# Values of an attention head projected transposed, turned in 32x32 blocks and moved by DMA

## What was changed

Values are projected like keys and queries: the weights are stationary and x is the moving operand, six matmuls of 512 keys for a bank, four banks for a head, with the feature on the partitions. VectorE turns such a bank in 32x32 blocks out of PSUM (`values_turn`), and four DMAs for each bank (`move_values`) bring the blocks into `v_raw`, from which ScalarE and GpSimd make the high and the low part, in two pieces for a head instead of four. The order of the keys is then that of the exponentials, and the projection of the keys takes its columns in order. The eight sums of ScalarE and VectorE go. ScalarE makes the high parts of the weights (`part_high`, `wo_high`) which GpSimd made; the raw weights of the keys share a buffer with those of the output, and the loads are ordered anew. In the first head the first three banks are turned into a free part of `prob`.

```diff
-        v_sum = sb("v_sum", [P, T, D])
-        w_raw = sb("w_raw", [P, 3, C, D])
+        v_raw = sb("v_raw", [P, 4, T, BLK])
+        v_turned = sb("v_turned", [P, 512])
+        w_raw = sb("w_raw", [P, 2, C, D])
...
+        part_raw = (w_raw[:, 0], wo_raw.rearrange("p (c d) -> p c d", c=C), w_raw[:, 1])
+        early_turned = [prob[:, E_RING - 1, j * 512:(j + 1) * 512] for j in range(3)]
...
+            def move_values(j, src, moved):
+                for i in range(4):
+                    sp.dma_start(v_raw[j * BLK:(j + 1) * BLK, i].rearrange("p b d -> p (b d)"),
+                                 src[i * BLK:(i + 1) * BLK, :]).then_inc(moved, 16)
...
             load_part(2, 1)
+            for j in range(3):
+                sp.wait_ge(s_vt, j + 1)
+                move_values(j, early_turned[j], s_vfirst)
...
-                    if p == 3 and left >= 1:
+                    if p == 4 and left >= 1:
                         sp.wait_ge(s_wo, count(1, h, 1))
-                    if p == 4 and left >= 2:
-                        sp.wait_ge(s_wsp[1], count(1, h, 2))
                     if p == 6 and left >= 2:
                         sp.wait_ge(s_wsp[0], count(1, h, 2))
+                    if p == 7 and left >= 1:
+                        sp.wait_ge(s_wsp[1], count(1, h, 2))
                     move(h, p, 3)
                     if p == 2 and left >= 2:
                         load_part(2, count(1, h, 2))
-                    if p == 3 and left >= 1:
-                        load_wo(count(1, h, 1))
-                    if p == 4 and left >= 2:
-                        load_part(1, count(1, h, 2))
+                    if p == 4 and left >= 1:
+                        load_part(1, count(1, h, 1))
                     if p == 6 and left >= 2:
                         load_part(0, count(1, h, 2))
+                    if p == 7 and left >= 1:
+                        load_wo(count(1, h, 1))
+                    if left >= 1 and p in (2, 4, 6, 7):
+                        j = (2, 4, 6, 7).index(p)
+                        sp.wait_ge(s_vt, count(4, h, 4 + j + 1))
+                        move_values(j, v_turned, s_vmv)
+            sp.wait_ge(s_vt, 4)
+            move_values(3, v_turned, s_vmv)
...
         @block.tensor
         def _(pe):
             def keys(bank):
-                dst = ps_s[:, bank, :].rearrange("p (b k) -> p b k", k=BLK)
+                dst = ps_s[:, bank, :]
                 n = 0
                 for c in range(C):
                     for w, x in ((0, xt_hi), (0, xt_lo), (1, xt_hi)):
-                        col = x[:, c, :].rearrange("p (b j k) -> p j b k", j=4, k=BLK)[:, bank]
-                        last = nc.tensor.matmul(dst, w_sp[:, 1, c, w, :], col, start=(n == 0), stop=(n == 3 * C - 1))
+                        last = nc.tensor.matmul(dst, w_sp[:, 1, c, w, :], x[:, c, bank * 512:(bank + 1) * 512], start=(n == 0), stop=(n == 3 * C - 1))
                         n += 1
                 last.then_inc(s_kproj, 1)
...
-            def values(dst, g):
-                for n in range(2):
-                    kb = 2 * g + n
-                    out = dst[:, n * 2 * D:(n + 1) * 2 * D]
-                    for c in range(C):
-                        nc.tensor.matmul(out.rearrange("p (a d) -> p a d", d=D), xt_hi[:, c, kb * P:(kb + 1) * P], w_sp[:, 2, c, :, :],
-                                         start=(c == 0), stop=(c == C - 1), skip_group_check=True)
-                        last = nc.tensor.matmul(out[:, 0:D], xt_lo[:, c, kb * P:(kb + 1) * P], w_sp[:, 2, c, 0, :],
-                                                start=False, stop=(c == C - 1), skip_group_check=True)
+            def values(dst, j):
+                n = 0
+                for c in range(C):
+                    for w, x in ((0, xt_hi), (0, xt_lo), (1, xt_hi)):
+                        last = nc.tensor.matmul(dst, w_sp[:, 2, c, w, :], x[:, c, j * 512:(j + 1) * 512],
+                                                start=(n == 0), stop=(n == 3 * C - 1))
+                        n += 1
                 last.then_inc(s_val, 1)
             def logits(t, half):
@@ -413,19 +432,18 @@
...
                     if t == 0:
-                        pe.wait_ge(s_vsum, count(8, h, 5))
-                        values(ps_v[0], 6)
-                    if t == 1:
-                        pe.wait_ge(s_vsum, count(8, h, 6))
-                        values(ps_v[1], 7)
+                        pe.wait_ge(s_vt, count(4, h, 2))
+                        values(ps_v[1], 3)
                     if t == 2:
-                        pe.wait_ge(s_vsum, count(8, h, 7))
+                        pe.wait_ge(s_vt, count(4, h, 3))
                         queries(ps_v[0], 1)
                     if t == 4:
-                        pe.wait_ge(s_vsum, count(8, h, 8))
+                        pe.wait_ge(s_vt, count(4, h, 4))
                         queries(ps_v[1], 2)
                     if t == 8:
-                        if final:
-                            pe.wait_ge(s_qlo, count(4, h, 2))
-                        else:
-                            pe.wait_ge(s_vsum, count(8, h, 8 + 1))
-                        queries(ps_v[0], 3)
+                        pe.wait_ge(s_qlo, count(4, h, 3))
+                        queries(ps_v[1], 3)
                     if not final:
-                        if t == 7:
-                            pe.wait_ge(s_qlo, count(4, h, 3))
-                            values(ps_v[1], 1)
-                        if t == 9:
-                            pe.wait_ge(s_vsum, count(8, h, 8 + 2))
-                            values(ps_v[1], 2)
                         if t == 10:
-                            pe.wait_ge(s_qlo, count(4, h, 4))
-                            values(ps_v[0], 3)
+                            pe.wait_ge(s_vt, count(4, h, 4 + 1))
+                            values(ps_v[0], 1)
                         if t == 12:
                             pe.wait_ge(s_wsp[0], count(1, h, 2))
-                            pe.wait_ge(s_vsum, count(8, h, 8 + 3))
+                            pe.wait_ge(s_qlo, count(4, h, 4))
                             queries(ps_v[1], 0)
-                        if t == 13:
-                            pe.wait_ge(s_vsum, count(8, h, 8 + 4))
-                            values(ps_v[0], 4)
                         if t == 14:
-                            pe.wait_ge(s_qlo, count(4, h, 4 + 1))
-                            values(ps_v[1], 5)
+                            pe.wait_ge(s_vt, count(4, h, 4 + 2))
+                            values(ps_v[0], 2)
                 if not final:
...
+            def part_high(part, h, k):
+                act.wait_ge(s_win[part], count(16, h, 16 * k + 16))
+                nc.scalar.copy(w_sp[:, part, :, 0, :], part_raw[part]).then_inc(s_whalf[part], 1)
...
-            def values_low_part(h, g, src, overwrites):
-                act.wait_ge(s_val, count(8, h, g + 1))
+            def values_high(h, half, overwrites):
+                act.wait_ge(s_vmv, count(256, h, 64))
                 if overwrites:
-                    act.wait_ge(s_vlo, count(4, before(h), g // 2 + 1))
-                nc.scalar.copy(v_sum[:, 2 * g:2 * g + 2, :],
-                               src.rearrange("p (n a d) -> p n a d", a=2, d=D)[:, :, 1, :]).then_inc(s_vb, 1)
-            def values_high(h, piece, overwrites):
-                act.wait_ge(s_vsum, count(8, h, 2 * piece + 2))
-                if overwrites:
-                    act.wait_ge(s_pv, count(16, h, piece // 2 - 1))
-                nc.scalar.copy(v_hi[:, 4 * piece:4 * piece + 4, :], v_sum[:, 4 * piece:4 * piece + 4, :]
-                               ).then_inc(s_vhi, 1)
+                    act.wait_ge(s_pv, count(16, h, half - 1))
+                kb = slice(half * KH, half * KH + KH)
+                nc.scalar.copy(v_hi[:, kb, :].rearrange("p b (i d) -> p b i d", i=4),
+                               v_raw[:, :, kb, :].rearrange("p i b d -> p b i d")).then_inc(s_vhi, 1)
...
             def head(h, first, final):
                 for t in range(T):
-                    if t == 1:
-                        values_low_part(h, 6, ps_v[0], not first)
-                    if t == 2:
-                        values_low_part(h, 7, ps_v[1], not first)
+                    if t == 2 and not final:
+                        act.wait_ge(s_val, count(4, h, 4))
+                        part_high(2, h, 1)
                     if t == 3:
                         queries_high(h, 1, ps_v[0])
+                        if first:
+                            act.wait_ge(s_vfirst, 3 * 64)
                     if t == 4:
                         values_high(h, 0, not first)
-                        values_high(h, 1, not first)
                     if t == 5:
                         queries_high(h, 2, ps_v[1])
+                    if t == 6:
+                        if not first:
+                            act.wait_ge(s_y, count(8, h, 0))
```

(148 more changed lines are left out.)

## The computation

```python
qkv = jnp.einsum('bsd,ed->bse', xn, Wqkv).reshape(B, S, 3 * H, D)   # B=1, S=2048, H=16, D=128
q, k, v = qkv[:, :, :H], qkv[:, :, H:2 * H], qkv[:, :, 2 * H:]
logits = jnp.einsum('bqhd,bkhd->bhqk', q, k) * D ** (-0.5)
w = softmax(logits, axis=-1)
out = jnp.einsum('bhqk,bkhd->bqhd', w, v).reshape(B, S, H * D)
x = x + jnp.einsum('bse,de->bsd', out, Wout) + ffn(xn)               # xn = layernorm(x)
```

## Where the time went without the edit

| | before |
|---|---|
| time, median of 3 | 1988.55 us |
| profiled execution: its own time | 1989.75 us |
| its span | 1988.0 us |
| granted TensorE clock, mean | 0.994 |
| TensorE busy | 1930.5 us (97%) |
| VectorE busy | 1606.4 us (81%) |
| GpSimd busy | 1405.5 us (71%) |
| ScalarE busy | 1269.3 us (64%) |
| DMA queue of SyncE, share of 16 engines | 61.3% |

### Its profile

The page is one execution under the profiler, slowest core; times in us unless marked ns, Lnnn a source line. Parts: engine busy times, 40 slices in busy tenths (PEclk is TensorE's granted clock), DMA queues, the critical chain, the costliest instruction groups (busy, mean ns, idle before and its releaser), DMA issues.

```text
span 1988.0 us, 34765 instructions
## 1 busy us (share of the span) xinstructions
PE 1930.5 (97%) x12196; PEld 1740.0 (88%) x12196; DVE 1606.4 (81%) x2152; ACT 1269.3 (64%) x1794; POOL 1405.5 (71%) x611
## 2 busy tenths in 40 slices
PE   5979999999999999999999999999999999999997
PEld 4868898998989999898999989898998989999886
DVE  6368888888878888887888888788888888888883
ACT  3446675766667676666767666676766666676663
POOL 3418686876858687685868768586876868687676
PEclk9999999999999999999999999999999999999998
DMA  3036667566666756665675666567566666757565
GB/s 105 0 69 157 145 156 165 138 161 142 154 139 156 168 135 159 144 154 139 156 168 137 160 142 154 137 157 167 137 158 143 155 146 152 168 131 163 135 161 138
DMA packets 184955, 285.69 MB, mean 144 GB/s; under 512 B 34048, under 2 KB 53184, under 8 KB 184768
## 3 DMA queue, kind: packets, MB, share of 16 engines
q1 hardware_dynamic: 184768, 283.32, 61.3%
HBM read 12.65 MB, written 2.10 MB: 7 GB/s over the span
## 4 chain that ended last, share of the span: by engine, by line
POOL 44%; issue 28%; PE 20%; DVE 3%; SPq 2%; ACT 1%; DMA 1%; POOLq 0%; DVEq 0%; ACTq 0%
POOL pt L984 37%; POOL v_lo L977 3%; PE ps_s L323 2%; PE ps_o L335 2%; PE ps_o L337 2%; PE ps_o L336 2%; PE ps_s L324 2%; PE ps_s L325 2%; SPq L242 2%; PE ps_s L369 2%; POOL w_sp L956 1%; POOL w_sp L952 1%; DVE row_max L829 1%; PE ps_s L293 1%; DVE prob L842 1%
## 5 line engine op out<-in xcount | busy, mean ns | idle before, releaser
L984 POOL TENSOR_TENSOR pt<-pt,pt_hi 128x2048 fp32r<-128x2048 f32 x256 | 1178.8, 4605 | 455.6 <-ACT pt_hi L613 455.5
L621 ACT ACTIVATE prob<-ps_s,neg_max 128x1024 f32<-128x1024 f32 x512 | 567.0, 1114 | 555.6 <-DVE neg_max L833 555.6
L842 DVE STREAM_TRANSPOSE prob<-prob 128x1024 f32<-128x1024 f32 x512 | 612.8, 1232 | 142.3 <-ACT prob L621 142.3
L829 DVE TENSOR_REDUCE row_max<-ps_s 128x1 f32<-128x1024 f32 x512 | 622.2, 1219 | 102.9 <-PE ps_s L325 77.7
L335 PE MATMUL ps_o<-pt_hi,v_hi 128*128 128x256 f32 x2048 | 582.9, 285 | 8.1 <-POOL pt L984 6.3
L337 PE MATMUL ps_o<-pt_hi,v_lo 128*128 128x256 f32 x2048 | 581.6, 284 | 0.0
L336 PE MATMUL ps_o<-pt,v_hi 128*128 128x256 f32 x2048 | 579.8, 283 | 0.0
L613 ACT CAST pt_hi<-pt 128x2048 fp32r<-128x2048 f32 x256 | 491.0, 1918 | 52.2 <-DMA pt<-prob 50.6
L323 PE MATMUL ps_s<-k_hi,q_hi 128*128 128x512 f32 x1024 | 410.6, 401 | 15.6 <-ACT prob L621 15.0
L325 PE MATMUL ps_s<-k_hi,q_lo 128*128 128x512 f32 x1024 | 401.4, 392 | 0.0
L324 PE MATMUL ps_s<-k_lo,q_hi 128*128 128x512 f32 x1024 | 401.1, 392 | 0.0
(11 more groups left out here) (94 smaller groups left out, 1905.3 us busy)
## 6 DMA issues: line engine op xcount, KB each, us to landing
pt<-prob SPq DMA_DIRECT2D x2048, 128.0 KB, 2.4
w_raw<-wqkv_dram SPq DMA_DIRECT2D x48, 128.0 KB, 2.5
y<-x_dram SPq DMA_DIRECT2D x4, 512.0 KB, 5.5
wo_raw<-wo_dram SPq DMA_DIRECT2D x16, 128.0 KB, 2.2
out_dram<-y SPq DMA_DIRECT2D x8, 256.0 KB, 2.9
w_raw<-w_dram SPq DMA_DIRECT2D x2, 704.0 KB, 8.7
w_raw<-w_dram SPq DMA_DIRECT2D x1, 640.0 KB, 10.5
w_raw<-w_dram SPq DMA_DIRECT2D x1, 64.0 KB, 10.3
```

The lines of the kernel that those rows point to most:

```text
L621: nc.scalar.activation(prob[:, t % E_RING, half * HALF:(half + 1) * HALF], ps_s[:, 2 * half:2 * half + 2, :].rearrange("p b n -> p (b n)") ...
L829: nc.vector.reduce_max(row_max[:, t, half:half + 1], ps_s[:, 2 * half:2 * half + 2, :].rearrange("p b n -> p (b n)"), AX_X).then_inc(s_mx, 1)
L842: nc.vector.transpose(tile, tile).then_inc(s_xp, 1)
L984: nc.gpsimd.tensor_tensor(raw, raw.bitcast(F32), pt_hi.rearrange("p t (i x) -> p (t i) x", i=4)[:, :, col], ALU.subtract).then_inc(s_pl, 1)
```

## Forecast, written ahead of the run

The prediction took TensorE as the bound: 29 us off for the values and 2 us for the keys, together 31 us, less 1 us for odd stalls, gave 1958 us, 8 times in 10 between 1950 and 1971.

## Timing with the edit

The edit saved 1.6% of the run time.

The kernel after takes 1957.7 us (median of 4, from 1954.49 to 1959.55) against 1988.28 us for the kernel before (median of 4): the ratio is 0.9842, with a 95% interval from 0.9829 to 0.9854. It is 30.6 us faster. Runs of the new kernel lie 5 us apart, those of the old one 1.2 us.

A forecast was written before the change was run, and what follows sets the result against it.

The forecast's parts named there:

- the main term: Values' projection on TensorE: eight groups cost 7.4 us per head, four new ones 5.56; 29 us less for 16 heads.
- Priced by starts: Pipelined TensorE matmuls cost their start-to-start time, not their duration: six query matmuls 1.39 us, a value group 0.92 us.
- Keys: Key projection: 24 gathered matmuls take 0.238 us each against 0.232; 0.15 us per head, 2 us in all.
- The rest moves beside the path: Work shifted among VectorE, GpSimd and ScalarE, weight rounding included, was given no price of its own.
- So I expect it to fit: Four value transfers per set take 2.5 us on the exponentials' queue, about the same as VectorE's last two transposes.
- took back 1 us: Allowance of 1 us for odd stalls, set against the 31 us saved.
- 31 us and 1 us for the two: Matmul savings of values and keys together 31 us; 1 us taken back for odd stalls.
- The prediction's way to slower: Queue still issuing when values are turned: next pair 2.5 us late, 80 us added, about 2037 us; slower 0.06.

## Afterwards

### Why the prediction was right, and which of its terms were not

**The main cause: the values' matmuls.** The prediction gave 1958 us, and the kernel takes 1957.7 us; that it is so close is luck, as the last paragraph of this part shows, but the main term was right. The prediction said that TensorE bounds the kernel and that four banks of six matmuls with 512 columns replace eight groups of eight small ones: 4 x 1.39 us instead of 8 x 0.92 us per head, 29 us in all. With only these matmuls changed, and all copies and sums left in place, TensorE's busy time fell by 29.6 us (1930.5 to 1900.9) and the kernel by 23.3 us, to 1964.63 us. The columns that pass through the array are the same, 12,288 per head: 64 matmuls of 192 columns on average before, 24 of 512 after. At 0.232 us for 512 columns they would take 5.57 us either way; the small ones took 7.36 us. In the trace of before a pair with 256 and 128 columns took 0.23 us where its 384 columns would need 0.17 us. Each of these matmuls has a weight load of its own, 0.19 us long and overlapping the next, and the loads too started some 0.116 us apart. That the surplus is the weight load, and not another fixed cost of each matmul, is argued and not shown: no run changed the one without the other. The Trainium skill, on the page "TensorE: Matmul & The Clock Gate", section "Back-to-back issue gap", says that in a stream of weight loads and matmuls the spacing is set by both; the trace agrees, with 0.115 us per small matmul where columns alone would give 0.087.

**Priced by starts.** The step that read costs from start to start held: a value bank is 1.39 us in the trace after, as the queries were. By the durations of the records (0.32 and 0.22 us for the two small kinds, 0.39 us for the large one) the gain would have been read as 32 x 0.54 - 24 x 0.39 = 8 us per head instead of 1.8, because the records overlap.

**Keys: right in kind, undersized.** The prediction allowed 2 us for keys whose columns are no longer gathered. The trace after has 5.46 us per head for 5.71 us, 4 us in all, and with the keys alone in order the kernel took 1984.42 us, 3.5 us less.

**"The rest moves beside the path" was wrong, by 9 us to the good.** The prediction looked at the engines' load, saw GpSimd at 74% of the middle, and gave the rounding of the weights no price. One of these small pieces stood on the path: before, GpSimd made the high and the low part of the output weights in a row, and TensorE stood still behind the second, 0.3 to 0.65 us in each head, 8.7 us in all 16 (in one head 0.96 us from the logits to the second output matmul, where it is 0.34 us without the stop). With only the rounding of the output weights moved to ScalarE the kernel took 1979.31 us, 9.3 us less; with that of all weights moved, 1978.43 us, 9.5 us less. So it was one wait and not GpSimd's load. The view of waits of the kernel before shows it with 4.4 us, and the prediction has no term for it; start to start it was twice that.

**"So I expect it to fit" was wrong for one set in four.** The prediction held that each set of four value transfers fits into the 2.5 us in which VectorE turns the last blocks of a pair, and took back 1 us. The set at the end of a head does take 2.47 us and ends before the turns do; but three times in the run the queue's jump to the start of its loop comes right behind it. There the queue issued the next pair 2.5 to 2.8 us late, and 0.03 us after the turns where no jump follows; in one of these heads ScalarE then waited 3.45 us for the pair, and TensorE stood for the exponentials and for the values' low parts. Without the set the queue jumps while it waits anyway, and issues 0.03 us after the turns there too. With this set left out after the first head (a quarter of the values is old then) the kernel took 1943.63 us, 13.7 us less than the whole change. The three heads behind a jump explain 7.3 us of it by the trace; for the rest, small stops in the other heads and at both ends of the run, leaving out the set and the wait for it removes it, and the runs do not show which of the two. The Trainium skill, on the page "Runtime: NRT & Kernel Launch", section "Instruction fetch mechanics", says that a taken branch to code outside of the window that an engine holds must fetch it before it goes on; the 2.5 to 2.8 us, found only behind the jumps, agree with that, though no run shows the fetch itself.

**The sum held because misses cancelled.** The values' matmuls, the keys and the rounding without any transfer gave 1951.57 us, 37.0 us less. Turning and moving the values took back 6.4 us, net of the sums that went: 7.3 us gained with three sets, 13.7 us lost with the fourth (both with the other differences of the whole change, the order of the loads among them). The prediction had 31 us and 1 us for the two; it was 6 us short on the one and 5 us on the other. Within the 37.0 us, too, two misses met: the new matmuls alone gave 6 us less than their 29, as TensorE's idle time rose by 4.3 us, with longer waits for GpSimd and stops at the loop's jump, and the rounding gave 9.5 us that had no price. The prediction's way to slower, the value transfers making the next pair late by 2.5 us, did come, but in three heads and not twice in each.

### What to carry to other kernels

Where TensorE is the bound, compare projections by their start-to-start spacing for equal columns: 12,288 columns took 7.36 us in 64 matmuls and 5.57 us in 24. Before calling moved work free, list the bounding engine's own short waits, times their number, from start to start: 0.3 to 0.65 us in each of 16 heads was worth 9.3 us. Look at what an issue queue does around the jump of its loop: here the next issue came 2.5 to 2.8 us late where four new issues stood right ahead of the jump, and on time where the queue was idle there.

### What the runs showed that was not expected

TensorE itself stops at the loop's jump in every run with the new value matmuls, and in none of the others. In the kernel after it stands in the middle of the first logits of the head:

```profile
907.08 0.39 PE L344 MATMUL ps_s<-k_hi,q_lo 128*128 128x512 f32 x1
909.21 0.39 PE L342 MATMUL ps_s<-k_hi,q_hi 128*128 128x512 f32 x1 [1.74 <-issue]
```

It waits for nothing that the profile names, three times per run, 3.0 to 4.6 us in all. VectorE stops there too: in the same head it stands 2.9 us with nothing named before its row maximum at 909.99. The runs with the old value matmuls lost 0.9 to 1.5 us behind each of these jumps to a wait for the exponentials instead. Why TensorE's own stop appears with 640 matmuls fewer stays open.

In one such head a stop was followed by a lower clock. TensorE was idle for 1.8 us of 4, waiting for the exponentials (kernel after; window, busy us of TensorE first, granted clock and DMA share near the end):

```profile
596.00:600.00 4.00, 2.22 (x13) 1.57 (x12) 0.36 (x1) 4.00 (x5) 2.37 (x1) 1.00 0.83 193
600.00:604.00 4.00, 4.00 (x14) 3.23 (x13) 3.50 (x5) 4.00 (x6) 4.00 (x2) 0.64 0.90 207
```

In the 4 us behind it the granted clock was 0.64 on average, and matmuls of 512 columns started every 0.43 us instead of 0.23, the lower of the two levels (1.2 against 2.4 GHz). Until it rose again, at about 604.5, that cost some 1.6 us beside the stop. The stop shown above, from 907.08 to 909.21, is as long and was not followed by it: the granted clock stayed at 1.00 from 907 to 919 us. What makes the difference no run shows.
